# Two TensorE stages of the first cross-attention, each cut into two halves of two batches at neighbouring positions of the slot

## The chip, the cores and the metric

One NeuronCore of a Trainium2 chip runs the whole program. The metric is the device time of one execution in microseconds (us).

## The reference

The model is a two-layer perceiver block over x (128 batches of 32 tokens, 256 features) with a context of 257 keys of 256 features per batch, all float32. The changed part is its first operation:

```python
Q = query @ Wq + bq                     # query = layernorm(x), 32 rows of 256 per batch
K = ref @ Wk + bk                       # ref = ctx_1024, 257 rows of 256 per batch
V = ref @ Wv + bv
scores = jnp.einsum('bqh,bkh->bqk', Q, K)
attn = jax.nn.softmax(scores, axis=-1) * norm_fact
return jnp.einsum('bqk,bkh->bqh', attn, V)
```

Behind it come causal self-attention, a quantised feed-forward layer, a cross-attention with 16 heads over the same context, a banded self-attention and a mixture of 8 experts with 2 chosen per token.

## The kernel before

The 4096 tokens are cut into 32 tiles of 128 rows, so one tile holds 4 batches (NB = 4) of 32 rows (S = 32). The program has two phases. `stack_phase` computes everything up to the router's logits; `expert_phase` sorts the tokens to experts and runs them.

In `stack_phase` the weights are folded first (x0_A = Wq Wkᵀ of the first cross-attention), so the scores are taken straight against the transposed context `cT` and the values straight from the context `cn`. The tiles then run through a software pipeline of slots. In slot s the 16-head cross-attention of tile s is computed in 8 half-batches (k = 0 to 7; `unit_scores`, `unit_probs_T`, `unit_values`, and `unit_fold` after every second half), and between them stand the steps of four other parts for other tiles: `cross0` for tile s+3, `self0` for tile s+2, `ffn` for tile s+1 and `self1` for tile s-1. Slots run from s = -3 to 32; cross0 works in the slots -3 to 28.

Every engine has its own hand-written instruction order made from the same scheme: a `table` maps a position 0 to 15 of the slot to a step, and position 2k and 2k+1 lie in half k. On TensorE (PE) half k is issued in this order: `unit_probs_T` of the half before, the steps of position 2k, `unit_scores` of half k for two head groups, `unit_fold` where there is one, the steps of position 2k+1, `unit_values` of the half before. At one position the parts come in the order cross0, self0, ffn, self1. Nothing reorders this but the engine itself; a step's wait holds everything behind it on that engine.

The steps of cross0 on PE: position 3 transposes the normalised rows (`norm_T`), 5 makes q (`c0_q`, L426), 8 the scores (`c0_scores`, L432), 11 transposes the probabilities (`c0_probsT`, L441), 12 the values (`c0_values`, L447), 14 transposes the result (`c0_attT`), 15 multiplies by Wv. Each of the two stages that the change touches makes 8 calls of matmul: for 2 slices of the contraction (k) and 4 batches (b), 128 rows by 32 columns of weights, 257 or 256 columns streamed, written to the 32 PSUM partitions of that batch. Their loops are:

```python
for k in range(H):
    for b in range(NB):
        i = mm(bank["cross0"][b * S:(b + 1) * S, 0:KEYS], qT["cross0"][:, k, b * S:(b + 1) * S], cT[m][:, b, k, :], start=k == 0, stop=k == H - 1)
```

A float32 matmul call becomes two LDWEIGHTS and MATMUL pairs (two passes) that stand next to each other in the compiled instruction stream. So one of these stages is 16 MATMUL records.

Other engines answer to them: ScalarE copies q out (position 5, L646), VectorE takes the row maximum of the scores (`c0_max`, position 9, L821) and adds the last key to the values (`c0_att`, position 13, L855), ScalarE takes the exponential (position 10). At position 13 PE also has `norm_T("router")` (L421), which waits for VectorE's normalised rows (`ro_norm`, position 12, L818). SyncE loads the context of a tile batch by batch (L340 to L342).

Of the kernel before, what the change touches and what calls it, by code (L numbers as in the profile page):

```python
# [25 lines left out]
S = 32  # L26
NB = P // S
D = 256
H = D // P
KEYS = 257  # L30
KT = (KEYS - 1) // P
# [95 lines left out]
RING = 4  # L127


def stack_phase(nc, t_in, const, logits, ps, constants, consts_loaded, zero, yrows, xres, xnorm, tiles, sem, sig, sb):  # L130
# [33 lines left out]
    cn = [c[:, 0:CN].rearrange("p (b k d) -> p b k d", b=NB, k=KT) for c in context]  # L164
    cT = [c[:, CN:CN + CT].rearrange("p (b h k) -> p b h k", b=NB, h=H) for c in context]
# [8 lines left out]
    def small(part, name, width=1):  # L174
# [11 lines left out]
    qT = {n: sb(f"{n}_qT", [P, H, P]) for n in ("cross0", "self0", "query1")}  # L186
# [8 lines left out]
    probT = {n: sb(f"{n}_probT", [P, KT if n == "cross0" else 1, P]) for n in ATT}  # L195
# [32 lines left out]
    c_in = [sem(f"context_in{m}") for m in range(RING)]  # L228
# [3 lines left out]
    pe_s = {n: Steps(sem("tensor_" + n), v) for n, v in {  # L232
        "cross0": ["normT", "q", "scores", "probsT", "values", "attT", "out"],
        "self0": ["normT", "qkv", "scores", "probsT", "values", "out"],
        "ffn_in": ["inT"],
        "ffn": ["up", "hiddenT", "down"],
        "query1": ["normT", "q"],
        "self1": ["out", "normT", "qk", "v_scores", "probsT", "values"],
        "router": ["normT", "logits"]}.items()}
    act_s = {n: Steps(sem("scalar_" + n), v) for n, v in {  # L240
        "cross0": ["normT", "q", "probs", "probsT", "attT"],
        "self0": ["normT", "qkv", "probs", "probsT", "attT"],
        "ffn_in": ["inT"],
        "ffn": ["gelu", "hiddenT"],
        "query1": ["normT", "q"],
        "self1": ["normT", "v", "probs", "probsT"],
        "router": ["normT"]}.items()}
# [19 lines left out]
    bank = {n: ps[:, 4 + i, :] for i, n in enumerate(PARTS)}  # L267
    bank["ffn_in"], bank["query1"], bank["router"] = bank["self0"], bank["ffn"], bank["self1"]

    def W(eng, s, r, k):  # L270
        eng.wait_ge(s.handle, s.at(r, k))
# [39 lines left out]
    with nc.Block() as block:  # L311
# [69 lines left out]
        def _(pe):  # L381
            mm = nc.tensor.matmul
# [20 lines left out]
            for k in range(H):  # L403
                t = mm(ps[:, 6, 0:D], bv_rep[:, k, :], setup_w["x1_woT"][:, k, :], start=k == 0, stop=k == H - 1)
# [5 lines left out]
            def product(out, pairs):  # L410

                for n, (a, b) in enumerate(pairs):
                    t = mm(out, a, b, start=n == 0, stop=n == len(pairs) - 1)  # L413
                return t

            def norm_T(part, at=0, src=None):
                def step(t, m):
                    W(pe, dve_s[part], t, "norm")
                    rows_ = (src or (lambda q: xn[part]))(m % 2)
                    for h in range(H):  # L420
                        i = tr(bank[part][:, at + h * P:at + (h + 1) * P], rows_[:, h * P:(h + 1) * P], ident[:])  # L421
                    i.then_inc(pe_s[part].handle, 1)
                return step
# [5 lines left out]
                    i = product(bank["cross0"][:, D + h * P:D + (h + 1) * P], [(x0_A[:, k, h * P:(h + 1) * P], xnT["cross0"][:, k, :]) for k in range(H)])  # L429
                i.then_inc(pe_s["cross0"].handle, 1)  # L430

            def c0_scores(t, m):  # L432

                W(pe, act_s["cross0"], t, "q")
                pe.wait_ge(c_in[m], (t - m) * (NB * 3 * 16 // RING) + NB * 3 * 16)
                for k in range(H):
                    for b in range(NB):
                        i = mm(bank["cross0"][b * S:(b + 1) * S, 0:KEYS], qT["cross0"][:, k, b * S:(b + 1) * S], cT[m][:, b, k, :], start=k == 0, stop=k == H - 1)
                i.then_inc(pe_s["cross0"].handle, 1)

            def c0_probsT(t, m):  # L441
                W(pe, act_s["cross0"], t, "probs")
# [1 line left out]
                    i = tr(bank["cross0"][:, D + k * P:D + (k + 1) * P], prob["cross0"][:, k * P:(k + 1) * P], ident[:])  # L444
                i.then_inc(pe_s["cross0"].handle, 1)

            def c0_values(t, m):  # L447

                W(pe, act_s["cross0"], t, "probsT")
                for k in range(KT):  # L450
                    for b in range(NB):
                        i = mm(bank["cross0"][b * S:(b + 1) * S, 0:D], probT["cross0"][:, k, b * S:(b + 1) * S], cn[m][:, b, k, :], start=k == 0, stop=k == KT - 1)
                i.then_inc(pe_s["cross0"].handle, 1)

            def c0_attT(t, m):
                W(pe, dve_s["cross0"], t, "att")
# [94 lines left out]
            def ro_logits(t, m):  # L551
                W(pe, act_s["router"], t, "normT")
                product(bank["router"][:, 0:EXP], [(xnT["router"][:, k, :], router[:, k, :]) for k in range(H)]).then_inc(pe_s["router"].handle, 1)

            table = {
                "cross0": {3: norm_T("cross0"), 5: c0_q, 8: c0_scores, 11: c0_probsT, 12: c0_values, 14: c0_attT, 15: c0_out},
                "self0": {3: norm_T("self0"), 4: s0_qkv, 5: s0_scores, 8: s0_probsT, 9: s0_values, 10: s0_out, 15: ff_inT},
                "ffn": {1: ff_up, 3: ff_bank_back, 7: ff_hiddenT, 8: ff_down, 11: norm_T("query1", D), 12: q1_q},
                "self1": {3: s1_out, 5: norm_T("self1"), 6: s1_qk, 7: s1_v_scores, 9: s1_probsT, 11: s1_values, 13: norm_T("router", D, lambda q: xn5[q]), 14: ro_logits}}
# [993 lines left out]
```

## Time and profile before

| | |
|---|---|
| time, median of 3 runs | 1885.81 us (1885.76 to 1887.81) |
| time of the profiled execution | 1885.81 us |
| its span, first to last instruction | 1884.0 us |
| PE matmul busy | 1693.4 us (90%) |
| VectorE (DVE) busy | 1069.8 us (57%) |
| ScalarE (ACT) busy | 851.5 us (45%) |
| GpSimd (POOL) busy | 641.3 us (34%) |

The span is the time in which the profile shows instructions; the time of an execution holds 1.8 us around it. Busy time is the union of an engine's instruction records. The stack phase runs to about 1150 us of the span, the expert phase from there.

### The profile page before, as it was taken

What the parts mean: (1) busy time and instruction counts of PE and PEld (TensorE: products, weight loads), DVE (VectorE), ACT (ScalarE), POOL (GpSimd) and SP (SyncE); (2) the same over time, 40 slices, a digit from 0 to 9 for tenths busy, and PEclk for the clock granted to TensorE, in tenths of its full rate; (3) what the DMA queues carried; (4) which work ended last, traced back from release to release, by engine and by line L of the source; (5) the groups of instructions that cost most, each with busy time, mean ns of one, the idle gap of its engine ahead of it and who ended that gap; (6) DMA issues with size and microseconds to landing.
All of it is one profiled execution on the core that took longest, in us unless ns stands there. A gap on an engine that the chain in (4) does not pass through costs nothing. (4 is left out here: it accounts for less than half of the span.)

```text
span 1884.0 us, 37634 instructions
## 1 busy us (share of the span) xinstructions
PE 1693.4 (90%) x12680; PEld 1413.0 (75%) x12713; DVE 1069.8 (57%) x3790; ACT 851.5 (45%) x2361; POOL 641.3 (34%) x1186
## 2 busy tenths in 40 slices
PE   3799999999999999999999999953899999999990
PEld 2477777777777777777777777741899999999990
DVE  4568877787887778788777878646111111111115
ACT  0466666666666666666666666521111111111110
POOL 0234433443443344344334434310233333333320
PEclk7799999999999999999999999975999999999995
DMA  9722322322232232223223220016555555555548
GB/s 309 247 77 88 95 88 77 94 88 82 87 94 90 79 92 88 82 88 95 89 75 95 87 63 13 7 70 218 195 184 178 184 179 183 179 183 178 184 140 273
DMA packets 124351, 235.30 MB, mean 125 GB/s; under 512 B 14448, under 2 KB 76400, under 8 KB 114096
## 3 DMA queue, kind: packets, MB, share of 16 engines
q1 hardware_dynamic: 117392, 214.87, 35.3%
q0 software_dynamic: 6816, 18.62, 2.7%
q8 instruction: 78, 1.28, 0.3%
q14 instruction: 65, 0.53, 0.1%
HBM read 203.16 MB, written 30.28 MB: 124 GB/s over the span
## 5 line engine op out<-in xcount | busy, mean ns | idle before, releaser
L687 ACT ACTIVATE x_prob<-ps,x_nmax 128x257 f32<-128x257 f32 x512 | 238.6, 472 | 227.1 <-DVE x_nmax L988 226.8
L1375 ACT ACTIVATE heT<-ps 128x512 f32<-128x512 f32 x142 | 84.8, 597 | 441.4 <-PE ps L1341 441.4
L1341 PEld LDWEIGHTS ps<-xeT,w_block 128*128 128x128 f32 x2272 | 266.2, 193 | 12.0 <-issue 7.8
L1341 PE MATMUL ps<-xeT,w_block 128*128 128x128 f32 x2272 | 266.8, 276 | 7.9 <-DMA w_block<-in_m_w 7.4
L413 PE MATMUL ps<-context,x_probT 128*128 128x128 f32 x2048 | 272.5, 276 | 1.0 <-ACT x_probT L681 0.8
L413 PEld LDWEIGHTS ps<-context,x_probT 128*128 128x128 f32 x2048 | 256.3, 192 | 9.6 <-DVE x_own L976 1.0
L1327 PE MATMUL ps<-w,heT 128*128 x1136 | 256.8, 380 | 0.0
L1327 PEld LDWEIGHTS ps<-w,heT 128*128 128x128 f32 x1136 | 210.9, 191 | 25.2
L988 DVE TENSOR_REDUCE x_nmax<-ps 128x1 f32<-128x257 f32 x512 | 191.9, 415 | 36.1 <-PE ps L574 36.1
L752 POOL TENSOR_TENSOR x_lastv<-context,x_prob 128x128 f32<-128x128 f32 x256 | 121.4, 474 | 227.0 <-ACT x_prob L687 227.0
L681 ACT ACTIVATE x_probT<-ps 128x512 f32<-128x512 f32 x224 | 133.7, 597 | 114.6 <-PE ps L568 111.5
L574 PE MATMUL ps<-context,query_blocks 64*128 64x257 f32 x1024 | 180.4, 429 | 0.6 <-POOL query_blocks L733 0.6
L568 PE MATMUL ps<-constants,x_prob 128*128 128x128 f32 x1024 | 162.3, 277 | 1.0 <-ACT x_prob L687 0.7
L1242 DVE COPY xeT<-ps 128x256 f32<-128x256 f32 x70 | 29.7, 425 | 227.2 <-PE ps L1318 227.2
L1388 POOL TENSOR_TENSOR rt_hold<-constants 128x1 f32<-128x1 f32 x142 | 27.4, 193 | 351.0 <-DVE from_ix L1237 193.4
L755 POOL TENSOR_TENSOR x_select<-constants,x_rinv 128x128 f32<-128x128 f32 x256 | 104.7, 409 | 122.3 <-DVE x_rinv L983 122.3
L1252 DVE COPY to_ix<-places 128x1 uint32 (+1 forms) x71 | 10.9, 154 | 228.6 <-PE ps L1327 228.6
L568 PEld LDWEIGHTS ps<-constants,x_prob 128*128 128x128 f32 x1024 | 118.8, 141 | 11.7 <-ACT x_prob L687 8.7
L582 PEld LDWEIGHTS ps<-constants,x_own 128*128 128x128 f32 x512 | 66.9, 191 | 55.6 <-DVE x_own L979 32.5
L574 PEld LDWEIGHTS ps<-context,query_blocks 64*128 64x128 f32 x1024 | 77.2, 185 | 40.8 <-issue 28.4
L976 DVE TENSOR_TENSOR x_own<-ps,x_lastv 128x128 f32<-128x128 f32 x256 | 74.3, 290 | 47.3 <-PE ps L413 36.6
L687 ACT ACTIVATION_READ_ACCUMULATOR x_prob<-ps,x_nmax 128x1 f32 x512 | 100.4, 196 | 0.0
(269 smaller groups left out, 3047.4 us busy)
## 6 DMA issues: line engine op xcount, KB each, us to landing
w_block<-in_m_w SPq DMA_DIRECT2D x71, 1024.0 KB, 4.9
context<-in_cT SPq DMA_DIRECT2D x128, 257.0 KB, 3.0
context<-in_cn SPq DMA_DIRECT2D x128, 256.0 KB, 3.3
context<-in_lastk SPq DMA_DIRECT2D x128, 128.0 KB, 3.6
yrows<-zero SPq DMA_DIRECT2D x1, 8192.0 KB, 28.6
w<-in_m_w SPq DMA_DIRECT2D x8, 1024.0 KB, 11.9
w<-yrows SPq DMA_DIRECT2D x16, 512.0 KB, 6.1
xin<-in_x SPq DMA_DIRECT2D x32, 128.0 KB, 3.3
```

What stands on the lines that cost most here:

```text
L413: t = mm(out, a, b, start=n == 0, stop=n == len(pairs) - 1)
L568: i = tr(ps[:, B_T, (g * KT + n) * P:(g * KT + n + 1) * P], p1[k % 2][:, g, n * P:(n + 1) * P], ident[:])
L574: mm(ps[:, g, 0:KEYS], qblk[m % 2][g * GD:(g + 1) * GD, k % 2, k // 2, :, :].rearrange("p h q -> p (h q)"), cT[m][g * GD:(g + 1) * GD, k / ...
L681: A(p1T[kk % 2][:].rearrange("p g k t -> p (g k t)"), ps[:, B_T, :], ACT.Copy).then_inc(t1_rest.handle, 1)
L687: A(p1[kk % 2][:, g, :], ps[:, g, 0:KEYS], ACT.Exp, bias=nmax1[kk % 2][:, g:g + 1], accum_out=rsum1[kk % 2][:, g:g + 1]).then_inc(e1_ok.ha ...
L752: tt(lastv[kk % 2][:], lastk[m][:, kk // 2, kk % 2 * P:(kk % 2 + 1) * P].rearrange("p (g d) -> p g d", g=2), p1[kk % 2][:, :, KEYS - 1:KEY ...
L755: tt(select[kk % 2][:], const["head_of_col"][:, kk % 2 * P:(kk % 2 + 1) * P].rearrange("p (g d) -> p g d", g=2), rinv1[kk % 2][:].unsqueez ...
L976: v_.tensor_tensor(om[q][:], own, lastv[q][:], ALU.add).then_inc(o1_ok.handle, 1)
L988: v_.tensor_reduce(nmax1[k % 2][:, g:g + 1], ps[:, g, 0:KEYS], AX, ALU.max, negate=True).then_inc(m1_ok.handle, 1)
L1327: t = mm(ps[:, 6 + b, 0:D], heT[b][:, k, :], w2[:, e, k, :], start=k == 0, stop=k == FK - 1)
L1341: t = mm(ps[:, 2 * b + n, f * P:(f + 1) * P], w1[b][:, k, lo:lo + P], xeT[b][:, k, :], start=k == 0, stop=k == H - 1)
L1375: A(heT[b][:, n * FK // 2:(n + 1) * FK // 2, :].rearrange("p k t -> p (k t)"), ps[:, 2 * b + n, :], ACT.Gelu).then_inc(heT_ok.handle, 1)
```

## The change

`c0_scores` and `c0_values` become functions of a part, 0 or 1, and each returns a step. Part 0 handles batches 0 and 1 and has the waits; part 1 handles batches 2 and 3 and signals. Inside a part the batch is now the outer loop and the contraction slice the inner one (`product` does both slices of one batch after another). Scores part 0 stands at position 7 and part 1 at position 8; values part 0 at position 12 and part 1 at position 13. The matmul calls are the same 8 per stage; no other engine's program changes.

```diff
-            def c0_scores(t, m):
-
-                W(pe, act_s["cross0"], t, "q")
-                pe.wait_ge(c_in[m], (t - m) * (NB * 3 * 16 // RING) + NB * 3 * 16)
-                for k in range(H):
-                    for b in range(NB):
-                        i = mm(bank["cross0"][b * S:(b + 1) * S, 0:KEYS], qT["cross0"][:, k, b * S:(b + 1) * S], cT[m][:, b, k, :], start=k == 0, stop=k == H - 1)
-                i.then_inc(pe_s["cross0"].handle, 1)
+            def c0_scores(part):
+                def step(t, m):
+                    if part == 0:
+                        W(pe, act_s["cross0"], t, "q")
+                        pe.wait_ge(c_in[m], (t - m) * (NB * 3 * 16 // RING) + NB * 3 * 16)
+                    for b in range(part * NB // 2, (part + 1) * NB // 2):
+                        i = product(bank["cross0"][b * S:(b + 1) * S, 0:KEYS], [(qT["cross0"][:, k, b * S:(b + 1) * S], cT[m][:, b, k, :]) for k in range(H)])
+                    if part == 1:
+                        i.then_inc(pe_s["cross0"].handle, 1)
+                return step
...
-            def c0_values(t, m):
-
-                W(pe, act_s["cross0"], t, "probsT")
-                for k in range(KT):
-                    for b in range(NB):
-                        i = mm(bank["cross0"][b * S:(b + 1) * S, 0:D], probT["cross0"][:, k, b * S:(b + 1) * S], cn[m][:, b, k, :], start=k == 0, stop=k == KT - 1)
-                i.then_inc(pe_s["cross0"].handle, 1)
+            def c0_values(part):
+                def step(t, m):
+                    if part == 0:
+                        W(pe, act_s["cross0"], t, "probsT")
+                    for b in range(part * NB // 2, (part + 1) * NB // 2):
+                        i = product(bank["cross0"][b * S:(b + 1) * S, 0:D], [(probT["cross0"][:, k, b * S:(b + 1) * S], cn[m][:, b, k, :]) for k in range(KT)])
+                    if part == 1:
+                        i.then_inc(pe_s["cross0"].handle, 1)
+                return step
...
-                "cross0": {3: norm_T("cross0"), 5: c0_q, 8: c0_scores, 11: c0_probsT, 12: c0_values, 14: c0_attT, 15: c0_out},
+                "cross0": {3: norm_T("cross0"), 5: c0_q, 7: c0_scores(0), 8: c0_scores(1), 11: c0_probsT, 12: c0_values(0), 13: c0_values(1), 14: c0_attT, 15: c0_out},
```

## Rows read from the trace of the kernel before

**Rows 1.** The page: span, busy row, a DMA issue (us to landing last).

```profile
span 1884.0 us, 37634 instructions
...
PE 1693.4 (90%) x12680; PEld 1413.0 (75%) x12713; DVE 1069.8 (57%) x3790; ACT 851.5 (45%) x2361; POOL 641.3 (34%) x1186
...
context<-in_lastk SPq DMA_DIRECT2D x128, 128.0 KB, 3.6
```

**Rows 2.** Busy time by stretch, the full slots: length, then busy us and instructions per engine.

```profile
100.00:1150.00 1050.00, 1009.88 (x8054) 803.08 (x8083) 817.90 (x2977) 677.10 (x1978) 423.87 (x803) 1.00 0.29 85
```

**Rows 3.** Waits of PE from 100 to 1150 us: total us, times, longest.

```profile
PE ps L421 <- DVE x_norm L818: 12.9, 28, 0.5
PE ps L413 <- DVE x_outT L993: 12.5, 28, 0.5
PE ps L582 <- DVE x_probT L1002: 10.0, 29, 0.8
PE ps L413 <- ACT x_probT L681: 4.6, 29, 0.2
```

**Rows 4.** Timeline of PE in one full slot, around both stages: start, length, instructions.

```profile
611.03 0.61 PE L511 MATMUL ps<-identb,ffn_hq 128*128 128x128 bf16 x8
611.48 1.08 PE L413 MATMUL ps<-w_a_Wv,self_normT 128*128 128x256 f32 x4
...
612.84 1.06 PE L413 MATMUL ps<-context,x_probT 128*128 128x128 f32 x8
613.73 0.60 PE L568 MATMUL ps<-constants,x_prob 128*128 128x128 f32 x4
614.26 1.08 PE L438 MATMUL ps<-context,cross_qT 128*32 128x257 f32 x16
615.27 0.33 PE L479 MATMUL ps<-constants,self_prob 128*128 128x128 f32 x1
615.43 1.04 PE L413 MATMUL ps<-f,ffn_hqT 128*128 128x256 bf16 x8
...
623.14 1.07 PE L452 MATMUL ps<-context,cross_probT 128*32 128x256 f32 x16
624.14 0.71 PE L522 MATMUL ps<-query_normT,x_B 128*128 128x128 f32 x4
624.78 0.70 PE L574 MATMUL ps<-context,query_blocks 64*128 64x257 f32 x4
625.95 0.44 PE L421 MATMUL ps<-constants,x_norm 128*128 128x128 f32 x2 [0.46 <-DVE x_norm L818]
```

**Rows 5.** Line L438 alone, one stage: records (x) begun up to four moments.

```profile
614.20:614.45 0.25, 0.19 (x4) 1.00 0.00 0
614.20:614.60 0.40, 0.34 (x8) 1.00 0.00 0
614.20:614.85 0.65, 0.59 (x12) 1.00 0.00 0
614.20:615.10 0.90, 0.84 (x16) 1.00 0.06 18
```

**Rows 6.** All passes of both lines from 90 or 100 us: duration ns min/median/max.

```profile
L438 PE MATMUL ps<-context,cross_qT x464: 377/381/406, 102.3 to 1128.0; 128*32 128x257 f32 x155
...
L452 PE MATMUL ps<-context,cross_probT x464: 378/379/404, 110.8 to 1136.9; 128*32 128x256 f32 x155
```

**Rows 7.** Timeline of SP, ACT and DVE in the same slot.

```profile
599.36 0.43 SPq L342 DMA_DIRECT2D context<-in_lastk  x1
...
606.75 0.62 ACT L646 ACTIVATE cross_qT<-ps,x_c 128x128 f32<-128x128 f32 x2
...
626.48 0.47 DVE L855 SCALAR_TENSOR_TENSOR cross_att<-lastq,cross_prob,ps 128x256 f32<-128x256 f32 x1
627.32 0.29 DVE L976 TENSOR_TENSOR x_own<-ps,x_lastv 128x128 f32<-128x128 f32 x1 [0.37 <-PE ps L413]
```

**Rows 8.** Timeline of PE in slot -2, before the pipeline is full.

```profile
54.65 1.07 PE L438 MATMUL ps<-context,cross_qT 128*32 128x257 f32 x16 [0.49 <-ACT cross_qT L646]
```

## The prediction

> **What bounds the kernel now.** I read the page first: PE is busy for 90% of the span and every other engine far less [rows 1]. Then the busy time by stretch: in the 1050 us in which the slots run full, PE's records cover 1009.88 us, at a granted clock of 1.00, that is 2.4 GHz, and DVE, the next, covers 817.90 us [rows 2]. The waits of PE over the same stretch name four places, and their sum, 12.9 + 12.5 + 10.0 + 4.6 = 40.0 us, is just what PE's records leave uncovered [rows 3]. So in a full slot PE sets the pace: what is added to it lengthens the slot, except where it fills one of these four waits. By count there are 28 or 29 of each, one per slot, so they are about 0.46, 0.45, 0.34 and 0.16 us per slot.
>
> The question is then what the two stages cost PE, and busy time alone hides that. A pass of L438 is 381 ns long and a pass of L452 379 ns [rows 6], but 16 such passes occupy PE for only 1.08 us [rows 4]. The look at one stage alone shows how: 4 records have begun by the first moment, 8 by the second, 12 by the third, 16 by the fourth [rows 5]. They begin in four rounds of four. One round is one pass for each of the four batches, and each batch has its own 32 columns of the array. The last round starts 0.38 us before the end, at 1.08 - 0.38 = 0.70 us, three rounds after the first with the start-up in it. For the length of a round I take 0.22 us: 4 passes of 256 columns over the whole array last 0.91 us, 0.23 each [rows 4], and (0.70 us less some start-up) / 3 is the same size. So a pass over a quarter of the array takes as long as one over all of it, and the stage is short only because four batches run side by side. That is the resource the change touches.
>
> **The change part by part.** It removes nothing and adds no call; each stage still has 8 calls and 16 passes. What it changes is which passes can be side by side.
>
> *Two batches at a time.* A half holds two batches, so two of the four column strips. Each batch has 2 slices x 2 passes = 4 passes on its own strip, and passes on one strip follow each other at 0.22 us. A half therefore needs 4 rounds at least, as much as the whole stage now. Between the halves stand steps over the full array (position 7 and 8 are parted by `unit_values` and `unit_probs_T`, position 12 and 13 by `unit_scores`), so the halves can't share rounds. Added: 4 rounds x 0.22 = 0.88 us for the scores and 0.88 us for the values, per slot.
>
> *Does a half reach its 4 rounds?* Inside a half the order is now all 4 passes of batch 0, then those of batch 1. The second batch's first pass stands behind 3 passes of its neighbour that can't start yet. In the stage now, the first pass of batch 3 stands behind the second passes of batches 0, 1 and 2, which can't start either, and it begins in the first round all the same [rows 5]. So the engine reaches past 3 blocked passes. There they were spread over three strips; here all 3 wait for one strip. If a strip could hold only fewer, the second batch would start one round late, and a half would take 5 rounds. I take 4 and keep 5 as a rival.
>
> The Trainium skill, "TensorE: Matmul & The Clock Gate", section Part 3: Packing small matmuls — row/col tiling, says that matmuls start and end strictly in program order and that only weight loads are pulled ahead. This trace disagrees: in strict order the 16 passes would need 9 rounds and not the four that it shows [rows 5]. By that rule, a half would need 7 rounds; it is a rival below.
>
> *Going in and out of the narrow stages.* Ordinary passes over 128 columns cost 0.89/8 = 0.11 us each (612.84 to 613.73). The 4 passes before the scores stage take 0.53 us until it starts (613.73 to 614.26) where 0.44 would do: 0.09 us going in. The stage takes 1.01 us to its successor for 4 x 0.22: 0.13 us inside. The pass behind it takes 0.16 us for 0.11: 0.05 us going out [rows 4]. Together 0.27 us each time PE enters such a stage, and the change adds one more entry for the scores. For the values the second half comes right behind `unit_scores`, which is a stage of 64-row passes; the way out of that one is paid today already. I take 0.20 us there, between 0.13 (only what lies inside) and 0.27.
>
> *The waits.* The scores' first half moves up by about 3 us, to 611.03. It needs q, which ScalarE has at 606.75 + 0.62 = 607.4 us, and the context, whose last piece is issued at 599.36 and lands some 3.6 us later [rows 1, 7]: both are there with over 3 us to spare, and nothing new waits. It delays the feed-forward and self1 steps at position 7, but their answers are wanted at positions 8 and 9, and the PE work between grew no less than it shrank. The values' second half stands before `norm_T("router")`, where PE now idles 0.46 us for DVE's x_norm [rows 3, 4]. DVE makes x_norm from work released at position 11, which the change doesn't delay. PE will come there about 1 us later, so this wait goes: -0.46 us per slot. What is late next is `c0_att`: it starts at 626.48 now and can start only when the second half's last pass is done. That half starts about 625.45 and lasts 1.08, so 626.5 to 626.9; DVE has 0.37 us of idle time before its next step [rows 7], and that step's own release by PE comes later as well. Nothing is charged. The other three waits lie at the beginning of a slot or its end, on round trips that start inside them; they stay.
>
> *The sum.* Scores 0.88 + 0.27 = 1.15. Values 0.88 + 0.20 - 0.46 = 0.62. Together 1.77 us per full slot. The 464 passes of each line from 100 us on are 464/16 = 29 full slots [rows 6]: 29 x 1.77 = 51.3 us. Three tiles pass cross0 in the slots before. There PE mostly waits (0.49 us in front of the scores stage itself [rows 8]), the two halves of the scores stand back to back in at least two of these slots, so they may still run four wide, and I charge 2 us for the three together (from nothing to three times 1.8). The expert phase and the last slots have no cross0. So +53 us: 1885.8 + 53 = 1939 us. The profiled execution took 1885.81 us, which is the median, so no correction is needed.
>
> Its own range: if the second entry for the values costs nothing and 0.15 us more is saved elsewhere, 1.4 x 29 = 41, so 1927; if nothing is saved on the wait for x_norm, 2.23 x 29 + 2 = 67, so 1952.
>
> **The rivals.**
>
> *Five rounds in a half.* A strip holds only a few waiting instructions, and the second batch starts a round late. Four halves x 0.22 = 0.88 us more per slot: 29 x 2.65 + 3 = 80, so 1966 us. For it: no row shows 3 blocked passes on one strip. Against it: 3 blocked passes are passed now.
>
> *Strict order.* The second batch starts only with the fourth pass of the first: 7 rounds a half. Four halves x 3 x 0.22 = 2.64 more per slot: 29 x 4.41 + 4 = 132, so 2018 us. Against it: the rounds of four [rows 5].
>
> *A new wait.* The later end of the values or the longer row of steps at position 7 makes DVE or ScalarE late for a half-batch's maximum or transpose. At the size of the waits there are, 0.5 us per slot, 15 us: 1954 us. For it: `c0_att` has little room. Against: DVE is busy 78% of the full stretch [rows 2].
>
> *A price per pass (not slower).* If the engine charged a narrow pass a quarter of a round whatever stands next to it, 1.01/16 = 0.063 us, each half would cost half a stage. Then only the entries count, 0.27 + 0.20, and the wait gives 0.46 back: nothing per slot, 1886 us. It decides if a half takes under about 0.65 us to its successor, and not 1.0. Against it: the starts bunched in fours, a round apart [rows 5]; for it: no row shows fewer than four side by side.
>
> **How the numbers follow.** Four rounds with the waits as argued 0.62; five rounds 0.14; a new wait 0.10; strict order 0.06; price per pass 0.05; 0.03 for anything else, part of it faster through waits that go. The predicted time is 1939 us. The range reaches from the low end of the first case over the new wait to the five rounds, 1926 to 1968, and leaves out strict order, the price per pass and the rest, with the tails of the others: about 0.18. By 0.2% (3.8 us), about what a measurement of this kernel can tell from no change: slower holds all but the price per pass and the rest, 0.93; same 0.05; faster 0.02.
>
> **What would show it.** Right: L438 and L452 (now at the line of `product`, L413, with 128*32 forms) in two groups of 8 passes per slot, each about 1.08 us long and about 1.0 us to its successor, starts in rounds of two; the wait of L421 for x_norm gone from PE's waits; the other three as before; a slot 1.77 us longer; granted clock still 1.00. Five rounds would show a half of about 1.2 us to its successor, strict order about 1.7, the price per pass about 0.6. Wrong would be, above all, a half that isn't 4 rounds long, or a new line among PE's waits.

## The result

The changed kernel takes 1930.86 us (median of 4 runs, 1928.44 to 1931.62) against 1886.07 us (4 runs of the kernel before on the same chip): it is 44.8 us slower; 1939 us was forecast, with 1926 to 1968 as the range. The ratio is taken from means and with three more runs of the changed kernel (1926.87 to 1928.68): 1.0227, 95% interval 1.0213 to 1.0242.

The page of the changed kernel: span, busy row, and the granted clock in 40 slices. Line numbers behind L440 are shifted by 4.

```profile
span 1928.1 us, 37634 instructions
...
PE 1752.2 (91%) x12680; PEld 1437.5 (75%) x12713; DVE 1071.5 (56%) x3790; ACT 856.5 (44%) x2361; POOL 642.5 (33%) x1186
...
PEclk7899999999999999999999999995799999999995
```

The same 12680 MATMUL records cover 1752.2 us where they covered 1693.4 [rows 1]; the span is 44.1 us longer. The busy times of VectorE, ScalarE and GpSimd differ from before by 5 us at most. Where in the program is it? The transpose of the feed-forward's hidden layer comes once per slot; its row in the kernel before and in the changed one gives the first and the last start.

```profile
L511 PE MATMUL ps<-identb,ffn_hq x256: 218/220/315, 73.3 to 1193.3; 128*128 128x128 bf16 x128
```

```profile
L515 PE MATMUL ps<-identb,ffn_hq x256: 219/219/230, 75.1 to 1238.6; 128*128 128x128 bf16 x128
```

The stretch between grew from 1120.0 to 1163.5 us: 43.5 of the 44.1 us. Ahead of it 1.8 us were added, behind it 1.2 us taken off. So the cost lies in the slots, as each full slot's own. Next, PE's waits from 100 to 1190 us, which here hold 28 slots.

```profile
PE ps L413 <- DVE x_outT L997: 12.6, 28, 0.5
PE ps L586 <- DVE x_probT L1006: 9.2, 28, 0.3
PE ps L413 <- ACT x_probT L685: 4.4, 28, 0.2
```

Of the four waits of [rows 3] three are as they were: the one for VectorE's x_probT is 0.33 us a slot in both kernels, and the 29th of before, 0.8 us long, lies at 1149 us. The one for x_norm is gone. The last line is no wait: in both of these traces the feed-forward stage there (`ffn_xqT`) has 3 records and 0.16 us idle ahead of them, while in e1 below, whose trace has 12712 MATMUL records, it has 4 and no idle time. PE isn't idle there: one record per tile is missing from the two traces.

The timeline of PE in one slot answers to [rows 4]; the halves are recorded at L413, the line of `product`.

```profile
605.90 0.63 PE L586 MATMUL ps<-constants,x_own 128*128 128x32 f32 x4
606.37 0.42 PE L446 MATMUL ps<-constants,cross_prob 128*128 128x128 f32 x2
...
608.32 0.60 PE L572 MATMUL ps<-constants,x_prob 128*128 128x128 f32 x4
608.85 1.06 PE L413 MATMUL ps<-context,cross_probT 128*32 128x256 f32 x8
609.84 0.71 PE L526 MATMUL ps<-query_normT,x_B 128*128 128x128 f32 x4
610.48 0.70 PE L578 MATMUL ps<-context,query_blocks 64*128 64x257 f32 x4
611.12 1.06 PE L413 MATMUL ps<-context,cross_probT 128*32 128x256 f32 x8
612.11 0.44 PE L421 MATMUL ps<-constants,x_norm 128*128 128x128 f32 x2
...
633.30 0.63 PE L586 MATMUL ps<-constants,x_own 128*128 128x32 f32 x4
633.87 1.07 PE L413 MATMUL ps<-context,cross_qT 128*32 128x257 f32 x8
634.87 0.62 PE L515 MATMUL ps<-identb,ffn_hq 128*128 128x128 bf16 x8
635.33 1.08 PE L413 MATMUL ps<-w_a_Wv,self_normT 128*128 128x256 f32 x4
...
637.58 0.60 PE L572 MATMUL ps<-constants,x_prob 128*128 128x128 f32 x4
638.11 1.07 PE L413 MATMUL ps<-context,cross_qT 128*32 128x257 f32 x8
639.11 0.33 PE L483 MATMUL ps<-constants,self_prob 128*128 128x128 f32 x1
...
644.50 0.42 PE L446 MATMUL ps<-constants,cross_prob 128*128 128x128 f32 x2
```

A slot is 644.50 - 606.37 = 38.13 us. Each half holds 8 passes and lasts 0.99 or 1.00 us to its successor, as long as a whole stage of 16 before. And PE comes to x_norm's transpose at 612.11 without waiting. The passes of one scores half, counted from its start up to four moments, begin in rounds of two, against rounds of four in [rows 5]:

```profile
633.80:634.05 0.25, 0.18 (x2) 1.00 0.82 279
633.80:634.25 0.45, 0.38 (x4) 1.00 0.76 264
633.80:634.50 0.70, 0.63 (x6) 1.00 0.93 211
633.80:634.80 1.00, 0.93 (x8) 1.00 0.82 153
```

### The profile page after: what moved, and what is told of

Its sections match the earlier page's. It is cut to its first block and busy times, and to the rows that moved or that the text cites. A ratio compares the mean times of both kernels' runs of the same rounds, so it can differ in the third digit from the quotient of the medians.

```text
span 1928.1 us, 37634 instructions
## 1 busy us (share of the span) xinstructions
PE 1752.2 (91%) x12680; PEld 1437.5 (75%) x12713; DVE 1071.5 (56%) x3790; ACT 856.5 (44%) x2361; POOL 642.5 (33%) x1186
## 5 line engine op out<-in xcount | busy, mean ns | idle before, releaser
L413 PE MATMUL ps<-context,x_probT 128*128 128x128 f32 x2048 | 272.4, 276 | 0.9 <-ACT x_probT L685 0.8
L413 PEld LDWEIGHTS ps<-context,x_probT 128*128 128x128 f32 x2048 | 256.1, 192 | 9.6 <-DVE x_own L980 1.0
L578 PE MATMUL ps<-context,query_blocks 64*128 64x257 f32 x1024 | 180.4, 429 | 0.0
L572 PE MATMUL ps<-constants,x_prob 128*128 128x128 f32 x1024 | 160.5, 275 | 1.4 <-ACT x_prob L691 1.3
L572 PEld LDWEIGHTS ps<-constants,x_prob 128*128 128x128 f32 x1024 | 119.3, 141 | 9.6 <-ACT x_prob L691 8.6
L586 PEld LDWEIGHTS ps<-constants,x_own 128*128 128x128 f32 x512 | 66.7, 190 | 55.6 <-DVE x_own L983 32.5
L578 PEld LDWEIGHTS ps<-context,query_blocks 64*128 64x128 f32 x1024 | 77.1, 184 | 40.2 <-issue 28.4
```

Of the source, the lines that this page charges most:

```text
L572: i = tr(ps[:, B_T, (g * KT + n) * P:(g * KT + n + 1) * P], p1[k % 2][:, g, n * P:(n + 1) * P], ident[:])
L578: mm(ps[:, g, 0:KEYS], qblk[m % 2][g * GD:(g + 1) * GD, k % 2, k // 2, :, :].rearrange("p h q -> p (h q)"), cT[m][g * GD:(g + 1) * GD, k / ...
```

## The experiments

Every ratio is against runs of the kernel before on the same chip.

**e1_order: the loop order alone.**

```diff
-                for k in range(H):
-                    for b in range(NB):
+                for b in range(NB):
+                    for k in range(H):
...
-                for k in range(KT):
-                    for b in range(NB):
+                for b in range(NB):
+                    for k in range(KT):
```

> Both stages whole and at their old positions, but batch by batch (batch outside, slice inside). Theory (four strips side by side, and the engine reaches past the blocked passes of a strip): the 16 passes still begin in four rounds of four, a stage takes 1.0 us to its successor, the time is that of before, 1886 us within 4. Rival, a strip holds only a few waiting passes, so each next batch starts a round late: 7 rounds, about 0.66 us more per stage, 29 x 1.3 = +38 us, 1924. Rival, the loop order is what cost the change its time and not the cut: 1931.

Measured: 1885.56 us, ratio 1.0006 (0.9997 to 1.0015). Line L438 of this kernel, records begun up to four moments of one stage:

```profile
614.25:614.50 0.25, 0.19 (x4) 1.00 0.00 0
614.25:614.70 0.45, 0.39 (x8) 1.00 0.00 0
614.25:614.90 0.65, 0.59 (x12) 1.00 0.00 0
614.25:615.20 0.95, 0.89 (x16) 1.00 0.06 17
```

Still rounds of four. In the order of the program the first pass of batch 3 stands behind 12 passes now, 9 of which can't start, 3 on each of three strips, and it begins in the first round. So at this depth no strip holds the next batch up, and the order of the loops is not what cost the time.

**e2_split_slice_outer: the change with the old order inside a half.**

```diff
-                    for b in range(part * NB // 2, (part + 1) * NB // 2):
-                        i = product(bank["cross0"][b * S:(b + 1) * S, 0:KEYS], [(qT["cross0"][:, k, b * S:(b + 1) * S], cT[m][:, b, k, :]) for k in range(H)])
+                    for k in range(H):
+                        for b in range(part * NB // 2, (part + 1) * NB // 2):
+                            i = mm(bank["cross0"][b * S:(b + 1) * S, 0:KEYS], qT["cross0"][:, k, b * S:(b + 1) * S], cT[m][:, b, k, :], start=k == 0, stop=k == H - 1)
```

The values likewise.

> The change with its halves at its positions, but inside a half the slice outside and the batch inside, as before. Theory: a half has two strips with 4 passes each whatever their order, so 4 rounds, 1.0 us: the time of the change, 1931 us within 4. Rival, the order inside costs: below 1931, in the extreme 1886.

Measured: 1929.29 us, ratio 1.0230 (1.0214 to 1.0245), the time of the changed kernel. The cut carries the whole cost.

**e3_split_by_slice: cut at the same positions, but by slice.** Part 0 does slice 0 of all four batches, part 1 slice 1.

```diff
-                    for b in range(part * NB // 2, (part + 1) * NB // 2):
-                        i = product(bank["cross0"][b * S:(b + 1) * S, 0:KEYS], [(qT["cross0"][:, k, b * S:(b + 1) * S], cT[m][:, b, k, :]) for k in range(H)])
+                    for b in range(NB):
+                        i = mm(bank["cross0"][b * S:(b + 1) * S, 0:KEYS], qT["cross0"][:, part, b * S:(b + 1) * S], cT[m][:, b, part, :], start=part == 0, stop=part == H - 1)
```

The values likewise.

> Cut at the same positions, but by contraction slice: part 0 does slice 0 of all four batches, part 1 slice 1. All four strips work in each part. Theory: 2 rounds a part, about 0.57 us to its successor; what is added is only the second entry, about 0.23 us for the scores (0.10 going in, 0.13 inside) and 0.12 us for the values, which the wait for x_norm takes up: +0.2 us per slot, 1893 us (1889 to 1898). Rival, cutting and moving the stages is what costs: near 1931.

Measured: 1891.77 us, ratio 1.0035 (1.0021 to 1.0048), or 6.7 us. Its parts in the timeline of PE:

```profile
612.70 0.64 PE L438 MATMUL ps<-context,cross_qT 128*32 128x257 f32 x8
...
616.52 0.64 PE L438 MATMUL ps<-context,cross_qT 128*32 128x257 f32 x8
...
624.96 0.64 PE L454 MATMUL ps<-context,cross_probT 128*32 128x256 f32 x8
...
627.77 0.44 PE L421 MATMUL ps<-constants,x_norm 128*128 128x128 f32 x2 [0.33 <-DVE x_norm L822]
```

The parts have 8 passes like the halves of the change, at the same four positions, and are 0.64 us long and not 1.06. The difference is only how many strips share a round: four or two. x_norm's wait is still there, shorter by the second entry.

**e4_moved_whole: both stages uncut, at positions 7 and 13.**

```diff
-                "cross0": {3: norm_T("cross0"), 5: c0_q, 8: c0_scores, 11: c0_probsT, 12: c0_values, 14: c0_attT, 15: c0_out},
+                "cross0": {3: norm_T("cross0"), 5: c0_q, 7: c0_scores, 11: c0_probsT, 13: c0_values, 14: c0_attT, 15: c0_out},
```

> Both stages whole in the old order, but the scores at position 7 instead of 8 and the values at 13 instead of 12. Theory: the place costs nothing, and PE still arrives too early for x_norm because as much work stands before it: 1886 us within 5. Rival, the new place of the scores or the later values bring waits that make up part of the change's 44 us: above 1895.

Measured: 1886.02 us, ratio 1.0004 (0.9995 to 1.0013). The places cost nothing: what is left of the change is the cut. x_norm's wait is still there, as expected.

**e5_batch0_twice: 4 more passes on one strip.**

```diff
+                i = product(bank["cross0"][0:S, 0:KEYS], [(qT["cross0"][:, k, 0:S], cT[m][:, 0, k, :]) for k in range(H)])
                 i.then_inc(pe_s["cross0"].handle, 1)
```

> The kernel before, with the scores of batch 0 computed a second time at the end of the scores stage (2 calls, 4 passes more, all on one strip; the output is the same). Theory (a strip takes 0.22 us a pass, whatever its width): four rounds more, +0.88 us per slot, 29 x 0.88 = +25, 1911 us (1907 to 1915). Rival, a narrow pass costs a quarter of a round, 0.063 us: +0.25 us per slot, +7, 1893 us.

Measured: 1910.81 us, ratio 1.0125 (1.0110 to 1.0141), or 24.8 us. The scores stage and its successor in PE's timeline:

```profile
627.52 1.08 PE L438 MATMUL ps<-context,cross_qT 128*32 128x257 f32 x16
628.42 1.03 PE L413 MATMUL ps<-context,cross_qT 128*32 128x257 f32 x4
629.38 0.33 PE L480 MATMUL ps<-constants,self_prob 128*128 128x128 f32 x1
```

The stage lasts 1.86 us for 1.01: 4 passes alone on their strip add 0.85 us, about what the four rounds of 16 passes on four strips take (4 x 0.22 = 0.88). In 29 slots that is the 24.8 us.

**e8_values_only: only the values cut.** In the changed kernel's table the scores are whole again.

```diff
-                "cross0": {3: norm_T("cross0"), 5: c0_q, 7: c0_scores(0), 8: c0_scores(1), 11: c0_probsT, 12: c0_values(0), 13: c0_values(1), 14: c0_attT, 15: c0_out},
+                "cross0": {3: norm_T("cross0"), 5: c0_q, 8: c0_scores, 11: c0_probsT, 12: c0_values(0), 13: c0_values(1), 14: c0_attT, 15: c0_out},
```

> Only the values cut in two, the scores whole at position 8. Theory: 0.87 us for four more rounds and 0.12 us for the second entry, less 0.53 us of the wait for x_norm: +0.46 us per slot, +13, 1899 us (1896 to 1903); the scores then account for the other 31 us. Rival, both stages cost alike: +22, 1908 us.

Measured: 1898.87 us, ratio 1.0061 (1.0046 to 1.0076), or 12.8 us. That leaves 32 us of the change's 44.8 to the scores, 1.1 us per slot. The values are cheap only because their second half stands where PE waited.

**e6_router_later and e7_router_later_after: the wait for x_norm, avoided by asking later.** Made to a kernel of either kind: the router's transpose moves to position 14 and its logits to 15.

```diff
-                "self1": {3: s1_out, 5: norm_T("self1"), 6: s1_qk, 7: s1_v_scores, 9: s1_probsT, 11: s1_values, 13: norm_T("router", D, lambda q: xn5[q]), 14: ro_logits}}
+                "self1": {3: s1_out, 5: norm_T("self1"), 6: s1_qk, 7: s1_v_scores, 9: s1_probsT, 11: s1_values, 14: norm_T("router", D, lambda q: xn5[q]), 15: ro_logits}}
```

ScalarE's `norm_T("router", D)` moves from 13 to 14 and VectorE's `ro_logits` from 14 to 15, and PE waits for the logits' copy ahead of the next writes to their bank: in `ff_up` for tile t - 3 and, as here, in `s1_out`.

```diff
                 W(pe, f1_ok, t * NB, NB)
+                if t >= 1:
+                    W(pe, dve_s["router"], t - 1, "logits")
```

> The kernel before, with the router's transpose at position 14 instead of 13 and its logits at 15 instead of 14, on every engine that has them, and with waits on the logits' copy ahead of the next writes to that bank. If the wait for x_norm is worth what its length says, 0.46 to 0.53 us in 28 slots: 13 to 15 us less, 1871 us (1869 to 1876). Rival, the wait turns up elsewhere (at the transpose of the result, or at the next slot's first stage): 1880 to 1890.

> The changed kernel with the same later router. Theory: its halves already cover the wait for x_norm, so moving the router gives it nothing: 1930 us within 4, and against e6 the change costs its full price, 1.10 + 0.99 = 2.09 us per slot, about 60 us. Rival, the wait's cover played no part in the change's time: it gains the same 14 us as the kernel before, 1917 us.

Measured: 1893.00 us for the first, ratio 1.0036 (1.0022 to 1.0050), and 1934.97 us for the second, ratio 1.0253 (1.0233 to 1.0272). The first expectation failed: 7 us slower instead of 14 faster, and outside the rival's 1880 to 1890 too. PE's waits in e6, 100 to 1150 us:

```profile
PE ps L413 <- issue: 10.9, 27, 0.4
...
PE ps L572 <- ACT x_prob L691: 8.6, 28, 0.3
```

The first line is the old wait for x_outT: it stands at the same place, 0.40 us a slot, and the profile names no releaser for it here. The wait for x_norm is gone, and a new one of 0.3 us per slot stands at L572, the transpose of the next half-batch's probabilities. DVE's timeline in e6 shows why: it runs without a gap, and the row maximum for that half-batch stands right behind x_norm; ScalarE's exponential waits for that maximum, and L572 for the exponential.

```profile
628.04 0.61 DVE L822 TENSOR_SCALAR ffn_in_norm<-x,ffn_in_moments,ffn_in_rstd 128x256 f32<-128x256 f32 x1
628.58 0.48 DVE L822 TENSOR_SCALAR x_norm<-x,router_moments,router_rstd 128x256 f32<-128x256 f32 x1
628.98 0.74 DVE L992 TENSOR_REDUCE x_nmax<-ps 128x1 f32<-128x257 f32 x2
```

PE's timeline gives the whole price:

```profile
628.58 1.16 PE L413 MATMUL ps<-context,x_probT 128*128 128x128 f32 x8
630.04 0.89 PE L572 MATMUL ps<-constants,x_prob 128*128 128x128 f32 x4 [0.30 <-ACT x_prob L691]
...
630.99 0.38 PE L421 MATMUL ps<-constants,x_norm 128*128 128x128 f32 x2
631.30 0.70 PE L578 MATMUL ps<-context,query_blocks 64*128 64x257 f32 x4
```

PE comes to this L413 0.80 us sooner: 0.53 us of the wait and 0.27 us of the transposes that stood ahead of it. It gives all of it back: the L413 step takes 1.46 us for 0.89 to L572, and L572 takes 0.73 for 0.50. The transposes used to fill time that PE had to spend anyway, and at their new place they cost 0.31 us. That is about the 0.28 us by which a slot grew (36.64 to 36.92 us), 8 us in 28 slots.

In the changed kernel the same edit gained nothing either, but 1934.97 us lies just outside the 1930 within 4 that was expected; a slot is 0.10 us longer than without it. The distance of 42 us between the two is less than the 60 expected, since the change covered e6's new wait too: with it L413 takes 0.99 us to the transposes and these 0.44, against 1.46 and 0.73, which is 0.76 us a slot.

**e9_ffn_norm_later and e10_ffn_norm_later_after: DVE's row of work made shorter there.**

```diff
-                          12: ff_norm, 14: ff_in},
+                          13: ff_norm, 14: ff_in},
```

> The kernel before with one entry of DVE's table moved: the feed-forward's normalise (0.61 us) from position 12 to 13, so that DVE makes x_norm and the next row maximum ahead of it. The later router gained nothing, because DVE runs without a gap from position 11 to 13 and the row maximum of half 6 stands behind x_norm: PE's wait only moved. Theory: what holds PE there is DVE's row of work, and taking 0.6 us out of its way takes the wait of L421 out of every slot: 0.45 to 0.53 us less in 28 slots, 1872 us (1870 to 1877). Rival, another chain (the last scores to their exponential) holds the same place: 1880 to 1886.

> The changed kernel with the same move on DVE. Theory: its second half of the values already covers that wait, so it gains nothing: 1930 us within 3, and the change would cost against e9 its price without cover, about 2.0 us per slot, 58 us. Rival, it gains too: 1917 us.

Measured: 1878.69 us for the kernel before with this edit, ratio 0.9958 (0.9944 to 0.9972), 6.8 us faster than before and the best of all; 1929.31 us for the changed kernel with it, ratio 1.0229 (1.0213 to 1.0245), no gain. PE's timeline in e9 at the place of the wait:

```profile
622.96 0.70 PE L574 MATMUL ps<-context,query_blocks 64*128 64x257 f32 x4
623.73 0.44 PE L421 MATMUL ps<-constants,x_norm 128*128 128x128 f32 x2
624.00 1.06 PE L413 MATMUL ps<-context,x_probT 128*128 128x128 f32 x8
624.89 0.78 PE L568 MATMUL ps<-constants,x_prob 128*128 128x128 f32 x4
625.51 0.38 PE L458 MATMUL ps<-constants,cross_att 128*128 128x128 f32 x2
```

L574 to L421 is 0.77 us and no longer 1.17 [rows 4], but L568 now takes 0.62 us to its successor where it took 0.50: PE meets the exponential's chain. So 0.28 us a slot are gained, half of what was expected, and 1878.69 us lies between the expectation and its rival. The distance from e9 to e10 is 50.6 us and not 58, as the change covers this hold at L568 too.

## Why the prediction was right, and where its terms were off

*PE sets the pace, a narrow pass costs a full round, a half needs 4 rounds.* Right, and this is nearly all of the change: halves of 0.99 and 1.00 us, starts in twos, and three runs that tell it from the rivals (e1: the order is free; e3: cut at the same positions, four strips, 6.7 us; e5: 0.85 us for 4 lone passes, so 0.21 a round where 0.22 was taken).

*Four rounds and not five, seven, or a price per pass.* Right. Five rounds had 0.14, and e1 goes further than the question asked: 9 blocked passes are reached past. Strict order, batch by batch, would need 13 rounds a stage in e1, where four are seen, and would make a half about 1.7 us long, where 1.0 is measured. The rule of the Trainium skill cited in the prediction ("TensorE: Matmul & The Clock Gate", Part 3) is that strict order of the matmuls; the measurements decide against it here.

*Going in and out.* Somewhat too dear. For the scores I took 0.88 + 0.27 = 1.15. The first half starts 0.57 us after L586, whose 4 passes otherwise take 0.47 (605.90 to 606.37): 0.10; it takes 1.00; and its successor, 8 bfloat16 transposes, takes 0.46 (634.87 to 635.33) for 0.45 [rows 4]: nothing on the way out. Together 1.10. For the values I took 0.88 + 0.20 = 1.08; the half takes 0.99 to its successor, and its neighbours take no longer for it: 0.99.

*The wait for x_norm goes.* Right, and worth a little more than its record. From L574 to L421 PE took 1.17 us before [rows 4]; without the half between it would now take the 0.64 from L578 to its successor. So 0.53 us were saved and not 0.46. Behind it a second hold went that was no wait by name and that I had not counted, at the transposes of the next half-batch's probabilities. Before and changed:

```profile
627.11 0.66 PE L568 MATMUL ps<-constants,x_prob 128*128 128x128 f32 x4
627.61 0.38 PE L458 MATMUL ps<-constants,cross_att 128*128 128x128 f32 x2
```

```profile
613.28 0.60 PE L572 MATMUL ps<-constants,x_prob 128*128 128x128 f32 x4
613.71 0.38 PE L462 MATMUL ps<-constants,cross_att 128*128 128x128 f32 x2
```

They take 0.43 us to their successor for 0.50, since PE, arriving later, finds the exponential done: 0.07 more. So the values cost 0.99 - 0.53 - 0.07 = 0.39 us and not 0.62, as e8 shows alone (12.8 us / 29 = 0.44; its slots grew by 0.40).

*The sum.* 1.10 + 0.39 = 1.49 us by these terms; a slot of 38.13 us less the 36.6 before (1128.0 - 102.3 less the 0.7 inside the last stage, over 28 slots [rows 6]) gives 1.5. I had 1.77: 29 x 0.27 = 8 us too many, which is nearly the whole miss.

*No new wait.* Right: the list of PE's waits has no new line. But the four waits that I added up to 40.0 us were three: 4.6 us of it, the last of [rows 3], is the missing record. I charged nothing to it, so the sum stands. `c0_att` did move, and DVE has an idle gap behind it, which costs nothing.

*The first three tiles.* I charged 2 us, and 75.1 stands against 73.3 us at the first start of L515, but not by the stage that I looked at. In the first slot the halves stand back to back, and the tile `cross_qT` in that stretch shows both sharing their rounds, four wide, at a granted clock of 0.50 (1.2 GHz, behind PE's long idle stretch):

```profile
34.20:34.50 0.30, 0.19 (x4) 0.50 1.06 390
34.20:34.95 0.75, 0.64 (x8) 0.50 1.07 400
34.20:36.00 1.80, 1.69 (x16) 0.50 1.08 373
```

Whether the 1.8 us belong to the change is open: with both stages whole that first start lies between 72.8 us (e6) and 74.7 us (e9).

## What to carry to other kernels

Ask of a narrow matmul not how long its record is but who runs beside it: PE's time is the number of rounds, so keep all four column strips busy between two full-array steps, and if such a stage must be cut, cut it so that each part still has all strips. An added piece of work costs less where the engine already waits, and a wait can be worth more than its record; but before moving work away from a wait, see what the releasing engine does next, because the wait may only move.

## What the runs showed of the hardware

PE started a matmul ahead of 9 earlier ones that had to wait for their strips (e1), and it did so across what the program had as two steps, when nothing stood between (the first slot of the changed kernel, 16 passes in four rounds). Two strips at 4 passes each and four strips at 4 passes each take the same 1.0 us; 4 passes on one strip, behind such a stage, add 0.85 us (e5). Entering a stage of 32-column passes costs 0.09 to 0.10 us when a full-array step stands ahead, and the stage takes 0.12 to 0.13 us more than four rounds of 0.22; the way out costs 0.05 us before a float32 transpose and nothing that could be seen before bfloat16 ones.
